# A gather and scatter graph layer: constant comparison operands in a PSUM bank, masks as instruction constants, the last product in the low tile's bank

**Trace summary.** One profiled execution on the slowest core, in us unless ns is written; L12 is line 12 of the kernel. 1 busy time (PEld: TensorE's weight loads), 2 busy tenths in 40 slices (PEclk: granted clock), 3 DMA queues, 4 the chain that ended last, 5 costly groups with the idle time before them and its releaser, 6 DMA issues. The chain is left out here.

```text
span 4533.2 us, 102790 instructions
## 1 busy us (share of the span) xinstructions
PE 3909.6 (86%) x34025; PEld 3097.9 (68%) x34025; DVE 2228.3 (49%) x3146; ACT 1549.6 (34%) x4098; POOL 3604.1 (80%) x2908
## 2 busy tenths in 40 slices
PE   2899888888888898988988988989898889888897
PEld 2677667666666676766766776767676667667676
DVE  5735664665566444444444444444444444444443
ACT  2342333333333333333333333333333333333334
POOL 6878888888888878787888788888788887888875
PEclk9977888788888888888888788888888888888887
DMA  5221111111111111111111111111111111111111
GB/s 158 51 45 36 36 41 39 37 40 38 39 37 38 39 39 38 38 38 38 38 38 39 38 39 38 38 38 39 38 38 38 38 38 38 39 38 38 38 39 33
DMA packets 329503, 188.40 MB, mean 42 GB/s; under 512 B 174158, under 2 KB 280183, under 8 KB 329067
## 3 DMA queue, kind: packets, MB, share of 16 engines
q0 software_dynamic: 91104, 93.41, 11.0%
q1 hardware_dynamic: 237329, 92.08, 8.8%
q10 hardware_dynamic: 884, 0.50, 0.0%
HBM read 172.29 MB, written 11.77 MB: 41 GB/s over the span
## 5 line engine op out<-in xcount | busy, mean ns | idle before, releaser
L168 POOL DMA_INDIRECT B_g<-B_tab,idx x2845 | 3579.5, 1258 | 871.2 <-issue 836.7
L981 DVE TENSOR_TENSOR big<-bank,big 33x42 f32 x806 | 155.2, 193 | 2218.6 <-PE bank L763 1912.8
L811 PE MATMUL bank<-ident,B_g 128*64 128x128 f32 x6448 | 628.2, 326 | 489.5 <-DMA B_g<-B_tab,idx 487.9
L770 PE MATMUL bank<-w,h 128*128 128x64 f32 x6448 | 1015.1, 307 | 0.0
L770 PEld LDWEIGHTS bank<-w,h 128*128 128x128 f32 x6448 | 897.2, 215 | 112.8 <-issue 35.0
L1004 DVE TENSOR_TENSOR S_oh<-low_r,blk_col 128x2304 bf16<-128x2304 int16 x379 | 966.7, 2551 | 0.0
L837 ACT ACTIVATE h<-bank 128x256 f32<-128x256 f32 x806 | 309.8, 384 | 1632.8 <-PE bank L770 1627.9
L822 PE MATMUL bank<-B_l,S_oh 128*128 128x192 bf16 x6822 | 826.5, 291 | 8.1 <-ACT rel_T L883 4.1
L811 PEld LDWEIGHTS bank<-ident,B_g 128*64 128x64 f32 x6448 | 445.2, 162 | 563.8 <-DMA B_g<-B_tab,idx 514.1
L822 PEld LDWEIGHTS bank<-B_l,S_oh 128*128 128x128 bf16 x6822 | 705.3, 116 | 122.4 <-issue 101.2
L847 ACT ACTIVATE h<-bank,b2c 128x512 f32<-128x512 f32 x806 | 554.0, 687 | 438.3 <-PE bank L795 438.3
(11 more groups left out here) (131 smaller groups left out, 1293.2 us busy)
## 6 DMA issues: line engine op xcount, KB each, us to landing
rel_r<-rel_tab SPq DMA_DIRECT2D x806, 64.0 KB
B_g<-B_tab,idx POOLq DMA_INDIRECT x2845
low_r<-low_tab SPq DMA_DIRECT2D x379, 32.0 KB
A_w<-A_tab SPq DMA_DIRECT2D x403, 15.8 KB
A_tab<-A_p SPq DMA_DIRECT2D x2, 1008.0 KB
big<-zeros SPq DMA_DIRECT2D x5, 322.3 KB
out_dram<-o_sb SPq DMA_DIRECT2D x10, 156.2 KB
big<-in_src SPq DMA_DIRECT2D x4, 384.0 KB
```

Source lines behind the costliest of these rows:

```text
L168: nc.gpsimd.indirect_dma_start(out=B_g[:, u, j, :], out_offset=None, in_=B_tab[:, :], in_offset=bass.IndirectOffsetOnAxis(ap=idx[:, u, j:j ...
L770: last = nc.tensor.matmul(z3[b][:, j * H3:(j + 1) * H3], h2[:, b, j * P:(j + 1) * P], w3[:], start=False, stop=(j == T - 1))
L811: last = nc.tensor.matmul(z1[b][f * H1:(f + 1) * H1, j * P:(j + 1) * P], B_g[:, u, f * 2 + j, :], ident[:], start=False, stop=(j == 1), ti ...
```

**Old kernel.**

| what | value |
|---|---|
| median of three runs | 4,549.04 us |
| the profiled execution's own time | 4,535.2 us |
| span of the profiled execution | 4,533.2 us |
| TensorE (PE) busy | 3,909.6 us (86%) |
| GpSimd (POOL) busy | 3,604.1 us (80%) |
| VectorE (DVE) busy | 2,228.3 us (49%) |
| ScalarE (ACT) busy | 1,549.6 us (34%) |
| mean granted clock of TensorE | 0.841 |

**Reference program.**

```python
h = jnp.maximum(_layernorm(x, axis=-1), 0.0)
x_j, x_i = h[src], h[dst]
m = jnp.concatenate([x_i, x_j - x_i], axis=-1)
m = relu(m @ W1 + b1)
m = relu(m @ W2 + b2)
m = relu(m @ W3 + b3)
m = m @ W4 + b4
s = jax.ops.segment_sum(m, dst, num_segments=12500)
cnt = jax.ops.segment_sum(ones, dst, num_segments=12500)
return x + s / jnp.maximum(cnt, 1.0)[:, None]
```

**Modification.** Bank 7, which held the result `y` of the last product, now holds four constants that VectorE copies there once: two rising and falling tables for the packing, `blk_col` and `w_col`. The comparisons for `OT`, for `S_oh` and of the packing read their constant from there. The comparisons of the packing are split into two, one for each half of a block. The masks of the packing are `tensor_scalar` instructions with the mask as an immediate number. The result `y` lies in bank 6 beside the low tile; its product comes after the second product of the same step, and waits for the readers of bank 6; the transposes of the packing come after the first product of a step. VectorE reads the low tile before `y` in a step.

```diff
-        h_off = [2 ** (j + 1) - 2 for j in range(HB)]
-        h_want = sb("h_want", [P, 2 ** (HB + 1) - 2])
-        l_want = sb("l_want", [P, 2 ** (HLO + 1) - 2 + LC])
-        bits = sb("bits", [P, 10], i32)
+        down = sb("down", [P, 2 ** HB])
+        up = sb("up", [P, LC])
...
+                table(down[:], [[-1, 2 ** HB]], 2 ** HB - 1)
+                table(up[:], [[1, LC]], S)
...
-                y = bank[7][0:DX, 0:W]
+                y = bank[6][0:DX, 256:256 + W]
+                fixed = bank[7]
+                c0 = [0, 2 ** HB, 2 ** HB + LC, 2 ** HB + LC + LB]
+                down_p, up_p, blk_p, w_p = fixed[0:QP, 0:c0[1]], fixed[0:QP, c0[1]:c0[2]], fixed[:, c0[2]:c0[3]], fixed[0:KA, c0[3]:c0[3] + 1]
...
@@ -757,10 +748,6 @@
                     def step(g, n, u):
                         h, v = u % 2, u // 2
                         r, t = slot(g)
-                        if live(g - 4):
-                            pe.wait_ge(segc_ready, g - 3)
-                            unless_zero(pe, acc_done, g - 4)
-                            nc.tensor.matmul(y, w4[:], seg_sb[:], start=True, stop=True).then_inc(y_ready, 1)
...
+                        if live(g - 4):
+                            pe.wait_ge(segc_ready, g - 3)
+                            unless_zero(pe, acc_done, g - 4)
+                            unless_zero(pe, low_sum, lows(n))
+                            unless_zero(pe, back_cp, rounds_copied(g - 1))
+                            nc.tensor.matmul(y, w4[:], seg_sb[:], start=True, stop=True).then_inc(y_ready, 1)
...
+                        if t is not None and 0 <= t - ROUND0 < len(ROUNDS):
+                            i = t - ROUND0
+                            pe.wait_ge(conv, 2 * r + 2)
+                            unless_zero(pe, back_cp, rounds_copied(g) - COPIES[i])
+                            unless_zero(pe, low_sum, lows(n))
+                            unless_zero(pe, acc_done, g - 3)
...
+                            pe.wait_ge(acc_done, g - 3)
...
+                    for c, t in ((slice(0, c0[1]), down), (slice(c0[1], c0[2]), up), (slice(c0[2], c0[3]), blk_col)):
+                        nc.vector.tensor_copy(fixed[:, c], t[:]).then_inc(fixed_set, 1)
+                    nc.vector.tensor_copy(w_p, w_col[:]).then_inc(fixed_set, 1)
+                    dve.wait_ge(fixed_set, 4)
...
                     def shift_h(j):
 
-                        s, w = 2 ** j, 2 ** (j + 1)
-                        link(nc.vector.tensor_tensor(field, p_h[:], bits[0:QP, j:j + 1].to_broadcast([QP, S]), ALU.bitwise_and))
-                        link(nc.vector.tensor_tensor(move.rearrange("q (a w) -> q a w", w=w), field.rearrange("q (a w) -> q a w", w=w),
-                                                     h_want[0:QP, h_off[j]:h_off[j] + w].unsqueeze(1).to_broadcast([QP, S // w, w]), ALU.is_equal))
+                        s, top = 2 ** j, 2 ** HB
+                        (m0, m1), (f0, f1) = halves_of(move, j), halves_of(field, j)
+                        link(nc.vector.tensor_scalar(field, p_h[:], S + 2 * s - 1, None, ALU.bitwise_and))
+                        nc.vector.tensor_tensor(m0, f0, over(down_p[:, top - s:top], j), ALU.is_equal).then_inc(cch, 1)
+                        links[0] += 1
+                        link(nc.vector.tensor_tensor(m1, f1, over(down_p[:, top - 2 * s:top - s], j), ALU.is_equal))
                         link(nc.vector.copy_predicated(p_h[:, 0:S - s], move[:, s:S], p_h[:, s:S]))
...
-                            link(nc.vector.tensor_tensor(low[:], word[:], c_low[0:QP, :].to_broadcast([QP, S]), ALU.is_lt))
+                            link(nc.vector.tensor_scalar(low[:], word[:], float(LN * 64), None, ALU.is_lt))
...
-                                last = nc.vector.scalar_tensor_tensor(out=o[:, c], in0=p, scalar=shift, in1=keep[0:QP, :].to_broadcast([QP, c.stop - c.start]),
-                                                                      op0=ALU.logical_shift_right, op1=ALU.bitwise_and)
+                            for c, p, shift, keep, o in ((slice(0, HC), p_h[:, 0:HC], 17, 2 ** 14 - 1, src_u), (slice(HC, S), p_l[:, 0:LC], 17, 2 ** 14 - 1, src_u),
+                                                         (slice(0, HC), p_h[:, 0:HC], 11, FAR_REL, rel_u), (slice(HC, S), p_l[:, 0:LC], 11, FAR_REL, rel_u)):
+                                last = nc.vector.tensor_scalar(o[:, c], p, shift, keep, ALU.logical_shift_right, ALU.bitwise_and)
...
+                        if h == 0 and packed(g) and live(g):
+
+                            dve.wait_ge(low_mm, lows(n))
+                            dve.wait_ge(z1_ready, g + 2 - U)
+                            nc.vector.tensor_reduce(B_g[:, u + 1, T - 1, :], low_ps.rearrange("p (k d) -> p d k", k=3), AX.X, ALU.add).then_inc(low_sum, 1)
...
-                        if h == 0 and packed(g) and live(g):
-
-                            dve.wait_ge(low_mm, lows(n))
-                            dve.wait_ge(z1_ready, g + 2 - U)
-                            nc.vector.tensor_reduce(B_g[:, u + 1, T - 1, :], low_ps.rearrange("p (k d) -> p d k", k=3), AX.X, ALU.add).then_inc(low_sum, 1)
...
-                            nc.vector.tensor_tensor(OT[:, w % 2, :], rel_r[0:KA, w % RR, :], w_col[:].to_broadcast([KA, S]), ALU.is_equal).then_inc(ot_ready, 1)
+                            nc.vector.tensor_tensor(OT[:, w % 2, :], rel_r[0:KA, w % RR, :], w_p.to_broadcast([KA, S]), ALU.is_equal).then_inc(ot_ready, 1)
...
-                                                    blk_col[:].unsqueeze(2).to_broadcast([P, LB, LC]), ALU.is_equal).then_inc(oh_ready, 1)
+                                                    blk_p.unsqueeze(2).to_broadcast([P, LB, LC]), ALU.is_equal).then_inc(oh_ready, 1)
...
```

More of the change, by code:

```diff
@@ L101, in build @@
         HB, HLO = 8, 7
-        h_off = [2 ** (j + 1) - 2 for j in range(HB)]
-        h_want = sb("h_want", [P, 2 ** (HB + 1) - 2])
-        l_want = sb("l_want", [P, 2 ** (HLO + 1) - 2 + LC])
-        bits = sb("bits", [P, 10], i32)
+        down = sb("down", [P, 2 ** HB])
+        up = sb("up", [P, LC])
         c_far = sb("c_far", [P, 1])
-        c_far_i = sb("c_far_i", [P, 1], i32)
-        c_src_i = sb("c_src_i", [P, 1], i32)
         c_low = sb("c_low", [P, 1])
@@ L271, in _, with table @@
                 nc.gpsimd.memset(zeros[:], 0.0).then_inc(zero_set, 1)
-                def table(t, pattern, base, up=0):
-                    nc.gpsimd.iota(t, pattern=pattern, base=base, channel_multiplier=up,
+                def table(t, pattern, base, rise=0):
+                    nc.gpsimd.iota(t, pattern=pattern, base=base, channel_multiplier=rise,
                                    allow_small_or_imprecise_dtypes=True).then_inc(iota_ready, 1)
@@ L598, in _ @@
                 dve.wait_ge(flag_ready, 1)
-                dve.wait_ge(pool_const, 18)
-                dve.wait_ge(iota_ready, 5 + HB + HLO)
+                dve.wait_ge(pool_const, 6)
+                dve.wait_ge(iota_ready, 6)
                 dve.wait_ge(base_set, 1)
@@ L653, in build @@
                 low_in = [fsem(f"low_in{v}") for v in range(RR)]
-                ones_set, blow_in, blow_ch, bl_ready = fsem("ones_set"), fsem("blow_in"), fsem("blow_ch"), fsem("bl_ready")
+                ones_set, fixed_set, blow_in, blow_ch, bl_ready = fsem("ones_set"), fsem("fixed_set"), fsem("blow_in"), fsem("blow_ch"), fsem("bl_ready")
                 o_ready, ot_ready, oh_ready = fsem("o_ready"), fsem("ot_ready"), fsem("oh_ready")
@@ L702, in lows @@
                 def lows(n):
-                    return max(0, n - NU2 + 1) if isinstance(n, int) else n - (NU2 - 1)
+                    return max(0, min(n, UN - 1) - NU2 + 1) if isinstance(n, int) else n - (NU2 - 1)
                 fblock = fast.enter_context(nc.Block())
@@ L779, in step @@
                             last.then_inc(seg_ready, 1)
[L780 to L788, removed]
                         if live(g - 1):
@@ L814, in step @@
                             last.then_inc(z1_ready, 1)
+                        if t is not None and 0 <= t - ROUND0 < len(ROUNDS):
[4 more added lines that the diff above has]
+                            unless_zero(pe, acc_done, g - 3)
+                            for k, j in enumerate(range(*ROUNDS[i])):
+                                lst, c = (src_d, j) if j < 2 * T - 1 else (rel_d, j - (2 * T - 1))
+                                last = nc.tensor.transpose(bank[6][:, k * QP:(k + 1) * QP], lst[:, c * P:(c + 1) * P], ident[0:QP, 0:QP])
+                            last.then_inc(back_tr, 1)
                         if h == 1 and packed(g + 1) and live(g + 1):
@@ L890, in _ @@
                     nc.vector.memset(h3[:], 1.0).then_inc(ones_set, 1)
-                    links = [0, 0]
+                    for c, t in ((slice(0, c0[1]), down), (slice(c0[1], c0[2]), up), (slice(c0[2], c0[3]), blk_col)):
+                        nc.vector.tensor_copy(fixed[:, c], t[:]).then_inc(fixed_set, 1)
```

(34 more changed lines are left out.)

**Outcome.** Change in run time: -10.7%.

The changed kernel takes 4,060.28 us, the median of four runs (4,050.68 to 4,075.61), against 4,549.56 us of the kernel before, measured beside it. The ratio is 0.8932, with a 95% interval of 0.89 to 0.8963: faster by 489 us. The profiled execution of the changed kernel is the longest of its four; the two profiled spans, 4,533.2 and 4,073.9 us, lie 459 us apart.

A forecast was written before the change was run, and what follows sets the result against it. GpSimd's gathers were taken to bound the kernel, TensorE close behind. From 4,535 us, steady pairs save 420, packing pairs 184 and first pairs 41, giving 3,890 us, raised to 3,920 us for returning waits; range 3,780 to 4,260 us.

The forecast's parts named there:

- GpSimd sets the pace and VectorE stretches its gathers: Steady stretch: seven gathers a pair bound the kernel; all-SBUF comparisons stretch them some 2.0 us; change gives about 9.2 us.
- TensorE's clock rises as its waits go: Steady stretch: TensorE, 9.5 us a pair at granted clock 0.85, speeds up as gather waits go; 8.1 us at full clock.
- The late last product costs TensorE 0.5 us a pair: Every even group: h2 waits behind the moved last product and the copy of seg_sb, about 0.5 us.
- the 30 us put on top of the whole sum for returning waits: Whole kernel: 3,890 us raised to 3,920 us for waits that reappear between TensorE and GpSimd.
- 108 pairs beside the packing save 1.7 us each, 184 us: Packing's stretch: 108 pairs save about 1.7 us each, 184 us of the sum.
- The first 24 pairs save 41 us: Start of the kernel: the first 24 pairs save 41 us of the sum.
- The sum: Whole kernel: savings of 420, 184 and 41 us, 645 us together, take 4,535 to 3,890 us; then 3,920 us.
- The other side, 4,640 us if PSUM freed nothing: Whole kernel: GpSimd not freed, later last product leaves 0.25 us a pair exposed, 4,640 us; slower by over 0.3%: 0.09.

The follow-up runs named there:

- run 961: Not a follow-up run: TensorE of the kernel before had run 961 matmul instructions from 140 to 275 us, against 854 in the changed kernel.

**Why the prediction was right in its cause and short in one stretch.**

The main cause of the gain is that the constants of the two one-hot comparisons came to lie in PSUM. With these two operands alone read from SBUF again, the changed kernel took 4,751.66 us instead of 4,060.28 us, and a gather lasted 1,304 ns instead of 954 ns on the mean from 2,000 to 3,000 us. Against that, 320 us were given away by the bank that the last product's result `y` shares with the low tile: with the result beside the first product's instead, and the waits on bank 6 for it gone, the kernel took 3,740.75 us. A pair of groups is the unit below; the steady stretch is what follows the packing, read from 2,000 to 3,000 us.

- **GpSimd sets the pace and VectorE stretches its gathers: right.** The steady stretch went from 10.74 to 8.92 us a pair, where 9.2 was forecast, and the comparisons themselves became no shorter (2,546 ns against 2,551 ns). A gather that starts inside the comparison for S_oh took 2.53 us before and takes 0.94 us now (both at 3,000 us). The page "SBUF — State Buffer" of the Trainium skill says, under "Who interferes with whom", that a VectorE instruction with two inputs in SBUF contends with a GpSimd instruction that reads SBUF. By that rule, the trace agrees: a gather reads its indices `idx` from SBUF, and one input moved to PSUM ends the stretch.
- **TensorE's clock rises as its waits go: right.** The granted clock of the steady stretch went from 0.85 to 1.00. With the operands of the two comparisons back in SBUF it was 0.84.
- **The late last product costs TensorE 0.5 us a pair: nearly.** The third product waits 0.38 us for h2 once a pair. But a second cost in the steady stretch had no term of its own, only the 30 us put on top of the whole sum for returning waits: the low product waits 0.68 us a pair until VectorE has read `y` from the same bank. TensorE's 881.54 us busy in 1,000 over 112.1 pairs are 7.86 us, and 7.86 + 0.38 + 0.68 = 8.92 us, the pace. At that point TensorE, not GpSimd, is the one that ends last.
- **108 pairs beside the packing save 1.7 us each, 184 us: this step failed.** They saved nothing. Between VectorE's additions of `y` for groups 48 and 264 the same 108 pairs took 11.68 us each where they had taken 11.41, 29 us more in all. The forecast gave GpSimd's relief to this stretch and took no account of the new wait. The relief came: from 400 to 1,400 us a gather lasted 1,011 ns on the mean where it had lasted 1,331 ns. But GpSimd then stood idle for 376 us of the 1,000, where it had been 187 us, and TensorE waited for no gather, where it had waited 128 us: TensorE was now the slower one. VectorE reads `y` only after S_oh and a slot of the packing, so in a slot that falls between them the low product, which comes next in TensorE's order, waited up to 5.1 us, and 127.5 us in 1,000. With the waits on bank 6 taken away and the packing's instructions left as they are, the stretch ran at 9.34 us a pair, where 11.41 less 1.7 is 9.7: for a kernel without the wait the forecast's size was right, and rather low.
- **The first 24 pairs save 41 us: wrong, they saved nothing.** The addition for group 48 comes at 371.26 us, where it came at 369.16 us. From 140 to 275 us TensorE ran 854 matmul instructions where it had run 961, at a granted clock of 0.60 where it was 0.90. Without the waits on bank 6 it ran 981, at 0.80, and that addition came at 352.73 us.
- **The sum: a miss partly made good by luck.** In the two profiled executions, 459 us apart, the time from the addition of group 264 to the last one fell by 491 us where 420 were forecast; the packing's pairs took 29 us more where 184 less were forecast, and the first 24 pairs 2 us more where 41 less were. The steady stretch gave more than its share and hid a part of the miss in the other two: 489 us by the medians against a forecast of 629 us.
- **The other side, 4,640 us if PSUM freed nothing.** This was priced too low. The move of the last product alone, with every constant operand in SBUF, took 4,781.9 us. In the steady stretch the time went to GpSimd: with the new order more of its gathers start near the beginning of the holds, and a gather lasted 1,294 ns on the mean where it had lasted 1,231 ns. The changed kernel with the one-hots' constants in SBUF took 4,751.66 us with the waits on bank 6 and 4,751.61 us without them, so these waits are not what cost there. That the gathers start earlier in the holds is read from the traces; which part of the new order brings it about was not tested.

**What to carry to other kernels.**

Where GpSimd issues gathers one behind the other, look at their durations and not at their sum: one instruction at 0.94 us and at 2.5 us side by side says that another engine holds it up, and moving one operand of that other instruction can be worth much though the instruction gets no shorter. A bank given to two users brings a wait from the reader of one to the writer of the other; read in the reader's program what stands ahead of that read in every stretch, not only in the steady one. A hidden wait costs nothing until what hid it goes: here the waits on bank 6 cost nothing while the comparisons read their constants from SBUF, and 320 us once these lay in PSUM.

**What the runs showed of the hardware.**

A gather is held when it starts inside a long comparison whose two operands lie in SBUF. From 2,000 to 3,500 us of the kernel before, 140 gathers started inside a comparison for S_oh and 140 inside one for OT; 278 of these 280 lasted over 1.0 us. In the changed kernel, with one operand in PSUM, 322 and 135 gathers started inside these comparisons, and none lasted over 1.0 us.

A held gather ends some 0.8 us after the VectorE instruction that held it (0.80 to 0.83 us for each of the 278; S_oh of the kernel before ends at 3,002.96 us, its gather at 3,003.77 us; a predicated copy of the changed kernel ends at 602.76 us, the gather of 601.80 us at 603.55 us). A gather that began before the comparison is not held: 0.94 us from 2,999.99 us, with S_oh beginning at 3,000.41 us.

The masks as instruction constants also made their instruction shorter. Over 101 x 1,024 int32 it took 1,211 ns with the mask as an operand and 679 ns as `tensor_scalar`. It holds GpSimd up all the same, as the timeline of the changed kernel shows:

```profile
615.47 0.68 DVE L921 TENSOR_SCALAR c_a<-p_l 101x1024 int32<-101x1024 int32 x1
615.54 1.43 POOL L164 DMA_INDIRECT B_g<-B_tab,idx  x1 [0.30 <-issue]
```

The page "VectorE: DVE Perf Modes" of the Trainium skill describes, under "Mode 2×_2P", a mode for instructions with one tensor input in SBUF that uses both read ports for two results a cycle. By that rule, the trace agrees in the duration: 679 ns for 1,024 elements is a little over half of 1,211 ns. Whether the second port is also what holds the gather was not tested.
